# Four-stage gated block on one core: one-product diagonals, a values projection ahead of the values, and half-precision exponentials cast by POOL

### What is the reference?

```python
# third stage: features = ctx_1024, latents = layernorm(x)
DIM, HEADS, DIM_HEAD = 128, 16, 64
x = _layernorm(features, gm, bm)
lat = _layernorm(latents, gl, bl)
q = (lat @ Wq)                                  # 4 x 256 x 1024, 16 heads of 64
kv_input = concatenate([x, lat], axis=1)        # 512 keys: 256 features, 256 latents
k = (kv_input @ Wk); v = (kv_input @ Wv)
sim = einsum('bhqd,bhfd->bhqf', q * SCALE, k)
sim = where(kv_mask, sim - max(sim), -inf)
out = einsum('bhqf,bhfd->bhqd', softmax(sim), v)
x_out = x_in + tanh(g_xattn[1]) * (out @ Wo)
```

### What does the change do?

The two products that scale the identity by a column of maxima become one product of the identity and the maxima, both broadcast. The two products that divide the values of two heads by their sums become one. For the last two key tiles (the latent keys) ScalarE takes the exponential in float32 alone, and POOL casts it to float16 before its subtraction. PE issues job "h" ahead of the values, and VectorE handles the low part of job "f" ahead of reading the values.

```diff
--- before.py
+++ after.py
@@ -374,6 +374,7 @@
         s.c_D_ready = sem("c_D_ready")
         s.c_P_lo = sem("c_P_lo")
         s.c_exp_done = sem("c_exp_done")
+        s.c_P_hi = sem("c_P_hi")
         s.c_O_ready = sem("c_O_ready")
         s.c_O_free = sem("c_O_free")
         s.v2_ones = sem("v2_ones")
@@ -1081,14 +1082,13 @@
                 scores_T(it, t, 1)
                 if t + 1 < STEPS_C:
                     row_max(it, t + 1, 1)
-                if "f" in jobs:
-                    job(it, (t, "f"), jobs["f"])
+                for place in "fh":
+                    if place in jobs:
+                        job(it, (t, place), jobs[place])
                 if t >= 1:
                     values(it, t - 1, t)
                 if b >= 1 and n in (2, 4):
                     project_ao(it, n // 2 - 1, job_no[t - 1, "c"], bank_wo)
-                if "h" in jobs:
-                    job(it, (t, "h"), jobs["h"])
 
             for p, j in enumerate(BEFORE):
                 job(0, (-1, p), j)
@@ -1160,7 +1160,10 @@
                     hi, full = (a.rearrange("p (h c) -> p h c", h=2) for a in (m.Ph[:, p % 2, r, :], m.Pf[:, r, :]))
                 else:
                     src, bias = banks[:, 4:6, :].rearrange("p h (k c) -> p h k c", k=2), 0.0
-                    hi, full = (a.rearrange("p k (h c) -> p h k c", h=2) for a in (m.Ph[:, p % 2, 2:4, :], m.Pf[:, 2:4, :]))
+                    full = m.Pf[:, 2:4, :].rearrange("p k (h c) -> p h k c", h=2)
+                if r == 2:
+                    act.activation(full, src, ACT.Exp, scale=DH2 ** -0.5, bias=bias).then_inc(s.c_exp_done, 1)
+                    return
                 act.activation(full, src, ACT.Exp, scale=DH2 ** -0.5, bias=bias)
                 act.activation(hi, src, ACT.Exp, scale=DH2 ** -0.5, bias=bias).then_inc(s.c_exp_done, 1)
 
@@ -1257,10 +1260,9 @@
             def spread_max(it, p, i):
 
                 dve.wait_ge(s.c_max_done, it * PAIRS + (2 * p + i + 1))
-                for h in range(2):
-                    at = (h * I + i) * P
-                    ins = dve.tensor_scalar(m.diag[:, p % 2, at:at + P], m.identb[:, :], m.nmax[:, p % 2, i, h:h + 1], None, ALU.mult)
-                ins.then_inc(s.c_D_ready, 1)
+                dst = m.diag[:, p % 2, :].rearrange("p (h i c) -> p h i c", h=2, i=I)[:, :, i, :]
+                dve.tensor_tensor(dst, m.identb[:, :].unsqueeze(1).to_broadcast([P, 2, P]), wide(m.nmax[:, p % 2, i, :], P), ALU.mult)\
+                    .then_inc(s.c_D_ready, 1)
 
             def take_mask(b):
                 dve.tensor_copy(m.maskrow[:, :], m.maskb[:, b, :]).then_inc(s.maskrow_ready, 1)
@@ -1277,9 +1279,7 @@
                 ch.link(dve.reciprocal(den.rearrange("p (h i) -> p h i", h=2), O[:, :, :, DH2]))
                 at = p % HP2 * P
                 dst = m.ao[:, :, at:at + P].rearrange("p i (h c) -> p h i c", h=2)
-                for hh in range(2):
-                    ins = dve.tensor_tensor(dst[:, hh, :, :], O[:, hh, :, 0:DH2], wide(den[:, 2 * hh:2 * hh + 2], DH2), ALU.mult)
-                return ins
+                return dve.tensor_tensor(dst, O[:, :, :, 0:DH2], den.rearrange("p (h i) -> p h i", h=2).unsqueeze(3).to_broadcast([P, 2, I, DH2]), ALU.mult)
 
             def step(it, t):
                 jobs, b, n = c_jobs(t), t // HP2, t % HP2
@@ -1295,14 +1295,15 @@
                         dve.wait_ge(s.c_max_done, it * PAIRS + (2 * t + 4))
                         take_mask(it + (b + 1))
                     spread_max(it, t + 1, 1)
+                if "f" in jobs:
+                    low(it, (t, "f"), jobs["f"])
                 if t >= 1:
                     ins = take_out(it, t - 1)
                     if b >= 1 and n in (2, 4):
                         ins = add_x3(it, b - 1, n // 2 - 1, bank_wo)
                     ins.then_inc(s.c_O_free, 1)
-                for place in "fh":
-                    if place in jobs:
-                        low(it, (t, place), jobs[place])
+                if "h" in jobs:
+                    low(it, (t, "h"), jobs["h"])
 
             for p, j in enumerate(BEFORE):
                 low(0, (-1, p), j)
@@ -1375,6 +1376,10 @@
                 for r in range(3):
                     kts = slice(r, r + 1) if r < 2 else slice(2, 4)
                     pool.wait_ge(s.c_exp_done, it * EXPS + (3 * p + r + 1))
+                    if r == 2:
+                        settle(pool, s.settled_pool)
+                        pool.tensor_scalar(m.Ph[:, p % 2, kts, :], m.Pf[:, kts, :], 1.0, 0.0, ALU.mult, ALU.add).then_inc(s.c_P_hi, 1)
+                        pool.wait_ge(s.c_P_hi, it * HP2 + (p + 1))
                     pool.tensor_tensor(m.Pl[:, p % 2, kts, :], m.Pf[:, kts, :], m.Ph[:, p % 2, kts, :], ALU.subtract).then_inc(s.c_P_lo, 1)
 
             for t in range(SPLIT_AT):
```

### Where does the old version spend its time?

How to read it: one execution, slowest core, us unless ns; L and a number is a source line. 1 busy time by engine, 2 the same in 40 slices (tenths; PEclk the granted TensorE clock), 3 DMA queues, 4 the chain that set the end, 5 groups by cost and what they waited for, 6 DMA issues and landing times.

```text
span 819.8 us, 16271 instructions
## 1 busy us (share of the span) xinstructions
PE 623.1 (76%) x5721; PEld 377.6 (46%) x5721; DVE 644.3 (79%) x1199; ACT 328.5 (40%) x565; POOL 414.4 (51%) x353
## 2 busy tenths in 40 slices
PE   6499667895595586561687889788878887789997
PEld 5376422542342343340334445444544455657776
DVE  5757898499689789879487888698779777478886
ACT  2333100421321321320265666466556664356651
POOL 4432366066356446885554545355444455256662
PEclk9999968598699599575599999999999999889999
DMA  7211000000000000040000000000000000000000
GB/s 195 65 32 53 27 0 0 1 1 2 1 0 0 0 0 0 22 132 27 26 1 2 2 2 1 4 2 2 2 3 2 2 1 2 2 1 0 0 0 26
DMA packets 14168, 13.04 MB, mean 16 GB/s; under 512 B 3120, under 2 KB 11936, under 8 KB 14112
## 3 DMA queue, kind: packets, MB, share of 16 engines
q1 hardware_dynamic: 14112, 12.25, 5.2%
HBM read 11.72 MB, written 0.52 MB: 15 GB/s over the span
## 4 chain that ended last, share of the span: by engine, by line
PE 43%; DVE 39%; issue 10%; ACT 3%; POOL 2%; DVEq 1%; DMA 1%; ACTq 0%; SPq 0%; POOLq 0%; PEld 0%
DVE nmax L1255 8%; DVE work L722 5%; DVE work L780 5%; DVE diag L1262 3%; PE banks L1733 3%; PE banks L1040 2%; PE banks L1063 2%; PE banks L470 2%; PE banks L1071 2%; PE banks L1439 2%; PE banks L1065 2%; PE banks L1064 2%; PE banks L1440 2%; PE banks L1441 2%; PE banks L1045 2%
## 5 line engine op out<-in xcount | busy, mean ns | idle before, releaser
L1378 POOL TENSOR_TENSOR attn<-work,attn 128x512 f16<-128x512 f32 (+1 forms) x96 | 142.1, 1482 | 147.4 <-ACT attn L1165 147.4
L722 DVE TENSOR_TENSOR work<-banks,gatev 128x512 f32<-128x512 f32 x120 | 79.0, 682 | 14.2 <-PE banks L472 13.8
L1255 DVE TENSOR_REDUCE nmax<-banks 128x2 f32<-128x1024 f32 x64 | 77.7, 1215 | 15.3 <-PE banks L1025 14.8
L1063 PE MATMUL banks<-work,attn 128*128 128x65 f16 x512 | 54.4, 200 | 44.9 <-DVE nmax L1255 37.9
L1262 DVE TENSOR_SCALAR diag<-identb,nmax 128x128 bf16<-128x128 bf16 x128 | 81.5, 677 | 2.2
L1063 PEld LDWEIGHTS banks<-work,attn 128*128 128x128 f16 x512 | 48.8, 101 | 59.6 <-DVE nmax L1255 42.5
L1486 POOL TENSOR_SCALAR work<-work 128x512 f16<-128x512 f32 x64 | 53.0, 851 | 35.8 <-ACT work L1418 33.1
L470 PE MATMUL banks<-weights,xbTh 128*128 128x512 f16 x120 | 49.6, 414 | 28.0 <-DVE work L722 26.1
L1424 DVE TENSOR_TENSOR work<-work 128x512 f16<-128x512 f32 x64 | 57.0, 949 | 12.2 <-POOL work L1486 12.2
L850 POOL TENSOR_TENSOR work<-work 128x512 f32<-128x512 f32 x24 | 30.4, 1267 | 62.0 <-DVE work L722 59.7
L1733 PE MATMUL banks<-ident,work 128*128 128x128 f32 x276 | 53.0, 330 | 8.6 <-DVE work L1933 3.0
(11 more groups left out here) (280 smaller groups left out, 1970.9 us busy)
## 6 DMA issues: line engine op xcount, KB each, us to landing
stage<-in_L_ffn_w SPq DMA_DIRECT2D x8, 512.0 KB, 3.8
stage<-in_L_ffn_Wkv SPq DMA_DIRECT2D x4, 640.0 KB, 3.9
stage<-in_L_ffn_Wq SPq DMA_DIRECT2D x2, 640.0 KB, 4.7
xt<-in_x SPq DMA_DIRECT2D x1, 512.0 KB, 4.2
ct<-in_ctx SPq DMA_DIRECT2D x1, 512.0 KB, 5.5
wo<-in_L_xattn_Wo SPq DMA_DIRECT2D x1, 512.0 KB
stage<-in_L_xattn_Wv SPq DMA_DIRECT2D x1, 512.0 KB, 3.4
stage<-in_L_xattn_Wq SPq DMA_DIRECT2D x1, 512.0 KB, 3.4
```

The source lines that it names most:

```text
L722: dve.tensor_tensor(heads8(m.prod[:, k, e, :]), heads8(bank_pj[c % 2][:, :]), wide(g, DH1), ALU.mult).then_inc(s.prod_ready, 1)
L1063: pe.matmul(o, ph, vh, start=(kt == 0), stop=False)
L1255: dve.tensor_reduce(m.nmax[:, p % 2, i, :], banks[:, 6:8, :], AX.X, ALU.max, negate=True).then_inc(s.c_max_done, 1)
L1378: pool.tensor_tensor(m.Pl[:, p % 2, kts, :], m.Pf[:, kts, :], m.Ph[:, p % 2, kts, :], ALU.subtract).then_inc(s.c_P_lo, 1)
```

### How long did it take before?

| quantity | before |
|---|---|
| median of 3 runs | 827.13 us (826.36 to 827.43) |
| the profiled execution's own time | 821.55 us |
| span of the profiled execution | 819.8 us |
| PE busy | 623.1 us (76%) |
| PE weight loads busy | 377.6 us (46%) |
| VectorE (DVE) busy | 644.3 us (79%) |
| ScalarE (ACT) busy | 328.5 us (40%) |
| POOL busy | 414.4 us (51%) |
| chain that ended last | PE 43%, DVE 39%, issue 10%, ACT 3%, POOL 2% |

### Faster or slower?

The edit saved 4.0% of the run time.

| quantity | before | after |
|---|---|---|
| median | 826.83 us (826.36 to 827.43, 4 runs) | 793.43 us (791.85 to 796.35, 4 runs) |
| ratio, 95% interval | 1 | 0.960 (0.957 to 0.963) |
| the profiled execution's own time | 821.55 us | 792.84 us |
| span of the profiled execution | 819.8 us | 791.1 us |
| VectorE (DVE) busy | 644.3 us | 620.0 us |

A forecast was written before the change was run, and what follows sets the result against it. The prediction took the attention step's ring of PE and VectorE, with PE waiting for the second row maximum, as the bound. It took 0.85 us off each of 31 steps, 26 us less, giving 801 us, 8 times in 10 between 791 and 812.

The forecast's parts named there:

- The step is a ring of PE and VectorE: Attention, 16 heads: PE from values to next first row maximum, then VectorE to second maximum; the change shortens both halves.
- The projection fills the wait: On PE, a 0.75 us values projection, formerly after the values, now fills the 0.93 us wait before them.
- 0.65 to 0.75 us in 29 steps: Forecast for the new order alone: each attention step loses the projection's time, 19 to 22 us in total.
- 0.85 us in 31 steps: Forecast attention gain per step after allowing for steps with less PE idle time: 26 us less in total.
- The two gains added: Moved projection plus one-product diagonals: 0.95 to 1.35 us per step, of which at most the 1.2 us idle time counts.
- The product takes 0.5 to 0.9 us, a gain of 0.2 to 0.6: On VectorE, one product over 256 elements replaces the step's first pair of diagonal products, which took 1.09 us.
- The cast costs nothing: POOL's added cast, about 1.14 us per step, was expected to cost no time because POOL is not on the ring.
- The way to a slower kernel: Busier POOL holds up VectorE's products, low parts come late; 0.3 us net loss per step gives 836 us; slower: chance 0.04.

### Why was the prediction right, and which sizes were off?

**The outcome and its main cause.** The kernel went from 826.83 to 793.43 us, where 801 us was forecast, between 791 and 812. The main cause is the new order on PE: a projection of about 0.75 us, which ran between the values and the next scores, now fills PE's wait for the second row maximum of the step. With PE's order alone the kernel took 803.9 us beside 824.0 us; with the new order on PE and VectorE 802.3 us beside 825.3 us. The one-product diagonals are the second cause: they alone gave 807.9 us beside 825.3 us. Against the final kernel without the cast, which took 791.4 us in the same set of runs, the order is worth 16.5 us on top of the diagonals, and the diagonals 10.9 us on top of the order (both figures with the two divisions made one); putting the two products back into the final kernel, cast and all, cost 14.5 us. The two shares alone, 23.1 and 17.4 us, add up to more than the 33.4 us of both. Both take from PE's wait for that maximum before the values, 37.9 us before: 6.5 us with the order alone, 30.0 us with the diagonals alone, 7.2 us with the whole change. The order also leaves fewer long first pairs for the diagonals to shorten, five in place of nine.

**"The step is a ring of PE and VectorE": right.** From the first to the last maximum the attention took 290.2 us and then 257.1 us, with the same work on PE (250.1 and 249.0 us busy). The gain lies there.

**"The projection fills the wait": right.** Moved alone it gave 20.1 us, where 0.65 to 0.75 us in 29 steps made 19 to 22.

**"0.85 us in 31 steps": the term that was mis-sized.** It measured (290.2 - 257.1) / 31 = 1.07 us. The two gains added, 0.95 to 1.35 us, held that figure; the deduction to 0.85, for steps in which PE would be saturated sooner, did not fit. The sum was read off one step of 8.2 us, and such a step became one of 7.6 us, 0.6 less. But the median step before was 9.2 us, and after it is 7.6. The nine steps whose first pair of products had taken 1.9 us or more, held up by POOL, lost 22.2 us, 2.5 each; the other 22 lost 0.5 each. The shortest pair took 0.41 us, and after the change no product took more than 1.44 us.

**"The product takes 0.5 to 0.9 us, a gain of 0.2 to 0.6": an average that came true by luck.** The first product of a step took 1.04 us on average, above that range; but the pair that it replaced took 1.35 us on average and not 1.09, so the mean gain was 0.3 us per step. In the typical step there was none: the median first pair and the median first product both took 1.09 us. With the diagonals changed alone, 17.6 of the 19.1 us that the attention lost went in the nine steps with the long first pairs. What is gained is one wait for POOL where two instructions waited twice, and not shorter work.

**"The cast costs nothing": true of the final kernel; elsewhere it stays open.** Taking it out of the final kernel gave 791.4 us, not to be told from 793.4. The way to a slower kernel that the forecast named, POOL holding up VectorE, is real as a hold-up: with the cast alone put into the kernel before, 71 of 128 products took over 0.5 us where 60 had. It was not shown to cost time there: that kernel took 820.8 and 826.5 us beside 824.0 us, and its first pairs, on the ring, were no longer (1.36 and 1.35 us). With the new order and two products, 807.9 us with the cast stands against 802.3 us without, and the first pairs took 1.33 and 1.08 us on average; this points to a cost, but the ranges of the times overlap, and the division differs too. For the 836 us of that forecast the cast would have had to cost about 1.15 us per step. In the final kernel it lengthens the first products (0.85 to 1.04 us on average) and shortens the second ones (1.15 to 0.72), as it separates them from a subtraction of 2.2 us, behind which 11 of 32 were held without it. Whether those two effects cancel exactly was not measured.

**Left open:** what VectorE's new order gives by itself, and the two divisions made one (0.49 us in the timeline before, 0.42 us after). Neither was run alone.

### What carries over to other kernels?

When PE waits for VectorE in every turn of a ring, look for PE work that stands behind the wait and does not depend on it; moved ahead, it can fill the wait (here a piece of 0.75 us gave 20.1 us over 29 turns, 0.69 each). Size such a gain from the distances of all turns, not from one: compare the median turn, and the longest ones, with the one you read. And where VectorE and POOL both work from SBUF, count VectorE's instructions as well as their length: a short one can cost as much as the instruction of POOL that it meets, and two short ones in a row can meet two.

### What did the runs show of the hardware?

- A product of 128 x 128 in bf16 took 240 ns at best and 2,159 ns at worst, the latter beside a POOL subtraction of 2.12 us. Two in a row beside two subtractions of POOL took 1.19 and 1.21 us: there VectorE got exactly one through between POOL's instructions.
- Who began first went first: a product of 256 columns took 0.43 us when it began 0.27 us ahead of POOL's subtraction, and 2.27 us when it began 0.14 us behind it.
- In the final kernel more work on POOL went with shorter products on VectorE (1,000 ns on average without the cast, 884 ns with it): a cast of 1.05 us stood where a subtraction of 2.2 us had stood when the second product came. With two products the cast made them longer: 631 ns with the order alone, 734 ns with order and cast.
